# A Mamba mixer, cross attention and FFN on eight cores: new order of calls on four engines, q copies and output scales moved

## The chip, the cores and the metric

One Trainium2 chip, all eight cores, each with one batch entry. The metric is the device time of the slowest core in microseconds (us), lower is better. Only float32 inputs and outputs occur.

## The reference

A pre-norm decoder layer with three blocks; `x` is (8, 112, 1024), the context (8, 375, 1024).

```python
h = x * rsqrt(mean(x * x) + EPS) * norm_w            # x is layernormed ahead of this
proj = einsum('bsd,od->bso', h, in_proj_w)           # 1024 -> 18560: gate, hid, B, C, dt
hBC = silu(causal_conv(hBC, conv_w, conv_b))         # 4 taps
dt = softplus(dt + dt_bias)
# 128 heads of 64 in 8 groups of 16; one chunk of 128 (112 steps and a pad)
M = einsum('bcihn,bcjhn->bcijh', Ch, Bh) * exp(segsum(A * dt))
y = einsum('bcijh,bcjhp->bcihp', M, hid * dt) + Dp * hid
yg = y * silu(gate)
y = yg * rsqrt(mean over its group (yg * yg) + EPS) * gnorm_w
x = x + (residual + einsum('bsd,od->bso', y, out_proj_w))
...
x = x + softmax(ln(x) @ ctx.T) @ ctx                 # cross attention, keys are the values
...
xf = ln(x)
routing = softmax(xf @ gate_w.T)                     # 8 experts
out = xf * (routing @ in_channel_scale) @ sign(weight).T * (routing @ out_channel_scale) + bias
x = x + out
```

## The kernel before, in words

The weights are streamed. They lie in HBM as units of 128 x 2048 floats (1 MB): unit 0 is the dt projection, then group by group the in-projection in nine units (slot 0: B and C; slots 1 to 4: hid in two halves of 512 columns, each in two halves of the contraction; slots 5 to 8: gate, likewise), and in slots 9 to 12 of the next group the out-projection of the group before (`unit_of`, L65). Group 0 has slots 0 to 8 only, the ninth step ("group 8") only the last four. That is 105 units, then the context and four FFN units. SyncE's queue (L274) starts each unit's transfer as soon as its place in a ring of eight is free.

Precision: a float32 product is made of three products in a faster float format. ScalarE rounds a unit to `w_hi` ("high half", `split_hi`, L734), VectorE computes the rest `w_lo` ("low half", `split_lo`, L1028), and PE multiplies h_hi by w_hi, h_lo by w_hi and h_hi by w_lo (`split_products`, L398). ScalarE runs five units ahead of PE, VectorE three. The first four units and the unit in slot 8 of each group are plain ("whole", L74): PE multiplies them in float32, with no split (L413).

Around each group's projections stands its state-space work, an assembly line over four engines:
- `evict` (ScalarE) copies a projection out of PSUM, `turn_pre` (PE) transposes it, `tap0` (ScalarE) and `taps` (VectorE) do the convolution, `silu` (ScalarE) closes it. Three batches (B and C, hid low, hid high): `(g, 0)` to `(g, 2)`.
- `cb` (PE) multiplies C by B, `cb_copy` (VectorE) copies it; `back` (PE) turns hid back to rows of time, `hid_evict` (ScalarE) copies it out.
- `seg` (PE) builds the exponents of four heads with masks that POOL loads (`load_seg`), `decay_exp` (ScalarE) takes exp, `decay_cb` (VectorE) multiplies by C B; four blocks a group. `y_product` (PE) multiplies by hid, half a group at a time.
- the skip product (POOL, L365) is D times hid; `y_add` and `y_gate` (VectorE), `gate_silu` and `square` (ScalarE), `group_scale` (POOL), `norm` (ScalarE) finish y; `turn_y` (PE), `y_high` (ScalarE), `y_low` (VectorE) make it the operand of the out-projection.

Every engine runs its calls strictly in the order in which they are written, and waits on semaphores at each. The order of the calls is written out by hand for each engine: a start (group 0), a loop over groups 1 to 6, and the last group (L563 for PE, L880 for ScalarE, L1204 for VectorE). `slot(g, i)` stands in each list for the unit in that slot: its matmuls on PE, the high half of the unit five further on ScalarE, the low half of the unit three further on VectorE.

Behind the last unit come the tail's steps: `centre` on VectorE, ten matmuls whose result nobody reads (`keep_warm`, L386), transposes of q, `q_high` (L872) and the q low halves, the scores (L672), softmax, the product with the context (L684), a layernorm, the router, input scales (L708), the FFN (L724) with `out_scales` (L650), and the stores. ScalarE signs the four FFN units (`split_hi(N_MIX)` and on, L756).

Of the kernel before, what the change touches and what calls it, by code (L numbers as in the profile page):

```python
# [18 lines left out]
HEADS, HP, G = 128, 64, 8  # L19
# [30 lines left out]
WARM_LN1, WARM_SOFTMAX, WARM_LN2, WARM_LOGITS, WARM_ROUTE = 10, 6, 7, 4, 1  # L50
# [33 lines left out]
def build(nc, x_d, w_d, par_d, gn_d, nw_d, rows_d, const32, seg_r0, seg_l0, ctx_t, ctx_n, gate_d, scales_d,  # L84
# [6 lines left out]
    with ExitStack() as ctx:  # L91
# [213 lines left out]
        def _(pool):  # L305
# [46 lines left out]
            for g in range(G):  # L352
                if g:
                    group_scale(g - 1)
                if g + 1 < G:
                    load_seg(g + 1)
                for h in range(2):

                    pool.wait_ge(hid_ev, 2 * g + h + 1)
                    if g:  # L360
# [5 lines left out]
                        .then_inc(skip_done, 1)  # L366

# [12 lines left out]
        def _(pe):  # L380
# [188 lines left out]
            slot(0, 3)  # L569
            slot(0, 4)  # L570
            turn_pre(0, 1)
            cb(0)
            slot(0, 5)
            back(0, 0)
            turn_pre(0, 2)
            slot(0, 6)
            slot(0, 7)
            slot(0, 8)
            for g in range(1, G - 1):
                slot(g, 0)  # L580
                back(g - 1, 1)
                seg(g - 1, 0)
                slot(g, 1)
                turn_pre(g, 0)
                seg(g - 1, 1)
                slot(g, 2)
                seg(g - 1, 2)
                y_product(g - 1, 0)
                seg(g - 1, 3)
                slot(g, 3)  # L590
                slot(g, 4)
                turn_pre(g, 1)
                y_product(g - 1, 1)
                slot(g, 5)
                slot(g, 6)
                slot(g, 7)
                cb(g)
                turn_pre(g, 2)
                turn_y(g - 1, 0)
                slot(g, 8)  # L600
                turn_y(g - 1, 1)
                slot(g, 9)
                slot(g, 10)
                slot(g, 11)
                back(g, 0)
                slot(g, 12)

            seg(G - 2, 0)
            slot(G - 1, 0)
            back(G - 2, 1)  # L610
            seg(G - 2, 1)
            turn_pre(G - 1, 0)
            slot(G - 1, 1)
            slot(G - 1, 2)
            seg(G - 2, 2)
            y_product(G - 2, 0)
            seg(G - 2, 3)
            slot(G - 1, 3)
            slot(G - 1, 4)
            y_product(G - 2, 1)  # L620
            cb(G - 1)
            turn_pre(G - 1, 1)
            slot(G - 1, 5)
            seg(G - 1, 0)
            slot(G - 1, 6)
            seg(G - 1, 1)
# [3 lines left out]
            slot(G - 1, 7)  # L630
            turn_y(G - 2, 1)
            slot(G - 1, 8)
            back(G - 1, 0)
            seg(G - 1, 3)
            slot(G - 1, 9)
            slot(G - 1, 10)
            back(G - 1, 1)
            y_product(G - 1, 0)
# [72 lines left out]
            out_scales(0)  # L711
            for f in range(N_FFN):
# [16 lines left out]
                if f == 0:  # L729
# [3 lines left out]
        def _(act):  # L733
# [155 lines left out]
            split_hi(5)  # L889
            silu(0, 0)  # L890
            slot(0, 0)
            slot(0, 1)
            evict(0, 1)
            tap0(0, 1)
            slot(0, 2)
            evict(0, 2)
            silu(0, 1)
            slot(0, 3)
            slot(0, 4)
            tap0(0, 2)  # L900
            slot(0, 5)
            hid_evict(0, 0)
            gate_silu(0, 0)
            gate_silu(0, 1)
            slot(0, 6)
            silu(0, 2)
            slot(0, 7)
            evict(1, 0)
            slot(0, 8)
            decay_exp(0, 0)  # L910
            hid_evict(0, 1)
            tap0(1, 0)
            decay_exp(0, 1)
            for g in range(1, G - 1):
# [3 lines left out]
                slot(g, 2)  # L918
                decay_exp(g - 1, 3)
                silu(g, 0)  # L920
                evict(g, 1)
                slot(g, 3)
                evict(g, 2)
                tap0(g, 1)
# [5 lines left out]
                norm(g - 1, 1)  # L930
                slot(g, 6)
                y_high(g - 1, 0)
                tap0(g, 2)
                slot(g, 7)
                slot(g, 8)
                silu(g, 1)
                y_high(g - 1, 1)
                slot(g, 9)
                slot(g, 10)
                slot(g, 11)  # L940
                gate_silu(g, 0)
                gate_silu(g, 1)
                slot(g, 12)
# [495 lines left out]
```

## Time and profile before

| | us |
|---|---|
| times of two runs | 440.9, 449.74 (median 445.32) |
| profiled execution | 440.16 |
| its span, slowest core (0) | 438.4 |
| spans of the other cores | 432.0 to 437.7 |
| PE busy | 402.4 (92%) |
| VectorE (DVE), ScalarE (ACT), POOL busy | 356.6, 330.5, 61.3 |
| moved by DMA | 120.66 MB, mean 275 GB/s |

How to read the rows further down. A line of stretches gives its start and end, its length, then for PE, PE's weight load, DVE, ACT and POOL the busy us and the number of instructions, then PE's granted clock (1.00 is 2.4 GHz, 0.50 is 1.2 GHz), the DMA share and GB/s. A wait line gives the engine and line that waited, whom it waited for, the us in total, how many times, the longest. A chain line and a timeline line begin with the start and the duration; what stands in brackets is the idle time ahead of it and who ended it. In the line of the clock each digit is a 40th of the span, in tenths.

### The profile page before, as it was taken

To read this page: it belongs to the slowest core of one execution; us is meant where nothing else is said; L and a number is where in the kernel's file an instruction comes from. 1 tells how busy PE (TensorE), PEld (TensorE's weight loads), DVE (VectorE), ACT (ScalarE), POOL (GpSimd) and SP (SyncE) were. 2 spreads that over 40 slices of the span, in tenths; PEclk is the share of its full clock that TensorE was granted. 3 is DMA by queue.
4 is the path that set the end of the run, shared out by engine and by line. 5 is a ranking of instruction groups with operands and counts; after the bars stand their busy time and mean duration, and the time that the engine had idled before them with its cause. 6 is when DMAs were issued, how large, how long until landed. Compare 5 with 4: busy or idle time off the path is not lost.

```text
span 438.4 us, 6444 instructions; the slowest of 8 cores (432.0 to 438.4 us)
## 1 busy us (share of the span) xinstructions
PE 402.4 (92%) x2312; PEld 301.9 (69%) x2312; DVE 356.6 (81%) x530; ACT 330.5 (75%) x428; POOL 61.3 (14%) x75
## 2 busy tenths in 40 slices
PE   4769798899999999999999999999999999867996
PEld 3526565667876787677768776877687767756755
DVE  3327968999899989998999899989999979962442
ACT  2337758898799879997999799979999898804420
POOL 1101101100050005001500150015001303210100
PEclk9896898999999999999999999999999999996977
DMA  8999999959998999899989998999899978891001
GB/s 162 318 323 327 310 339 339 332 201 264 327 332 327 268 336 341 306 292 330 329 301 298 332 331 299 304 321 339 296 291 329 338 278 256 214 259 77 0 0 43
DMA packets 18130, 120.66 MB, mean 275 GB/s; under 512 B 2541, under 2 KB 3262, under 8 KB 4021
## 3 DMA queue, kind: packets, MB, share of 16 engines
q1 hardware_dynamic: 17202, 118.83, 83.5%
q0 software_dynamic: 896, 1.41, 1.5%
q8 instruction: 19, 0.31, 0.3%
q14 instruction: 13, 0.11, 0.1%
HBM read 119.59 MB, written 0.63 MB: 274 GB/s over the span
## 4 chain that ended last, share of the span: by engine, by line
PE 60%; DMA 12%; issue 9%; DVE 9%; POOL 4%; ACT 4%; SPq 2%; POOLq 0%; DVEq 0%; ACTq 0%
PE proj L402 28%; PE acc L445 13%; DMA raw<-in_w 12%; PE proj L413 5%; PE y_ps L532 3%; POOL skip L365 3%; DVE w_lo L1039 2%; PE acc L724 2%; PE seg_ps L518 1%; PE proj L672 1%; ACT w_hi L758 1%; DVE conv L1145 1%; DVE decay L1159 1%; DVE w_lo L1043 1%; DVE y L1168 1%
## 5 line engine op out<-in xcount | busy, mean ns | idle before, releaser
L1043 DVE TENSOR_TENSOR w_lo<-raw,w_hi 128x2048 fp32r<-128x2048 f32 x61 | 140.0, 2342 | 10.3 <-ACT w_hi L758 10.3
L758 ACT CAST w_hi<-raw 128x2048 fp32r<-128x2048 f32 x61 | 115.5, 1920 | 12.5 <-DMA raw<-in_w 12.5
L402 PE MATMUL proj<-w_hi,h_hi 128*112 128x512 f32 (+1 forms) x272 | 107.9, 397 | 5.6 <-DVE w_lo L1043 5.6
L402 PE MATMUL proj<-w_lo,h_hi 128*112 128x512 f32 (+1 forms) x272 | 103.1, 379 | 0.0
L402 PE MATMUL proj<-w_hi,h_lo 128*112 128x512 f32 (+1 forms) x272 | 103.0, 379 | 0.0
L1039 DVE SCALAR_TENSOR_TENSOR w_lo<-raw,gnw,w_hi 128x1024 fp32r<-128x1024 f32 x64 | 79.4, 1292 | 2.3 <-ACT w_hi L752 2.3
L752 ACT ACTIVATE w_hi<-raw,gnw 128x1024 fp32r<-128x1024 f32 x64 | 69.8, 1149 | 0.9 <-DMA raw<-in_w 0.9
L1145 DVE SCALAR_TENSOR_TENSOR conv<-t_pre,par,conv 128x111 f32<-128x111 f32 (+2 forms) x240 | 59.6, 324 | 8.3 <-ACT conv L792 8.3
L402 PEld LDWEIGHTS proj<-w_hi,h_hi 128*112 128x112 f32 x272 | 48.6, 179 | 19.5 <-issue 6.1
L402 PEld LDWEIGHTS proj<-w_lo,h_hi 128*112 128x112 f32 x272 | 48.5, 178 | 12.9
L402 PEld LDWEIGHTS proj<-w_hi,h_lo 128*112 128x112 f32 x272 | 48.8, 179 | 11.9 <-issue 0.3
L413 PE MATMUL proj<-raw,h_all 128*112 128x512 f32 (+2 forms) x112 | 43.2, 535 | 3.1 <-DMA raw<-in_w 2.4
L445 PE MATMUL acc<-w_hi,y_hi 128*112 128x512 f32 x112 | 45.3, 404 | 0.0
L445 PE MATMUL acc<-w_lo,y_hi 128*112 128x512 f32 x112 | 44.1, 393 | 0.0
L445 PE MATMUL acc<-w_hi,y_lo 128*112 128x512 f32 x112 | 44.0, 393 | 0.0
L792 ACT ACTIVATE conv<-t_pre,par 128x112 f32<-128x112 f32 x80 | 29.5, 446 | 18.1 <-PE t_pre L383 17.6
L365 POOL TENSOR_TENSOR skip<-hid,rows 112x512 f32<-112x512 f32 x16 | 35.1, 2212 | 15.5 <-ACT hid L806 15.4
L346 POOL DMA_DIRECT2D seg_r<-cs_pos x8 | 5.3, 666 | 224.6 <-PE seg_ps L518 218.0
L413 PEld LDWEIGHTS proj<-raw,h_all 128*112 128x112 f32 x112 | 19.1, 187 | 20.0 <-issue 15.2
L1159 DVE TENSOR_TENSOR decay<-decay,g_cb 112x448 f32<-112x448 f32 x32 | 19.4, 627 | 10.1 <-ACT decay L815 10.1
L445 PEld LDWEIGHTS acc<-w_lo,y_hi 128*112 128x112 f32 x112 | 19.5, 174 | 6.5
L445 PEld LDWEIGHTS acc<-w_hi,y_lo 128*112 128x112 f32 x112 | 19.5, 174 | 5.6
(191 smaller groups left out, 491.6 us busy)
## 6 DMA issues: line engine op xcount, KB each, us to landing
raw<-in_w SPq DMA_DIRECT2D x108, 1024.0 KB, 16.1
raw<-in_ctx_t SPq DMA_DIRECT2D x1, 1504.0 KB, 11.0
raw<-in_ctx_n SPq DMA_DIRECT2D x1, 1500.0 KB
raw<-in_w SPq DMA_DIRECT2D x1, 512.0 KB, 9.1
decay<-in_x SPq DMA_DIRECT2D x1, 448.0 KB, 4.3
hid<-in_norm_w SPq DMA_DIRECT2D x1, 448.0 KB, 6.4
hid<-in_ffn_bias POOLq DMA_DIRECT2D x1, 448.0 KB, 11.8
seg_r<-in_seg_r POOLq DMA_DIRECT2D x1, 444.5 KB, 9.8
```

Source lines behind the costliest of these rows:

```text
L365: nc.gpsimd.tensor_tensor(*by_head, rows[:, 2, heads].unsqueeze(2).broadcast_to([S, HPH, HP]), ALU.mult)\
L402: mm = pe.matmul(dst, l[:, k, :], w(u)[:, cols(j)], start=first and j == 0 and n == 0, stop=last and j == len(k_tiles) - 1 and n == 2)
L413: mm = pe.matmul(proj[c % 2][0:S, 0:width], h_all[:, k, :], raw_slot(u)[:, j * width:(j + 1) * width], start=(first and j == 0), stop=(las ...
L445: mm = pe.matmul(bank[0:S, 0:hi - lo], l[:, k, :], w(u)[:, n * D + lo:n * D + hi], start=(g in (0, G - 1) and k == 0 and m == 0), stop=(g ...
L532: mm = pe.matmul(y_ps[lo:hi, n * HP:(n + 1) * HP], decay[:, head, lo:hi], hid[:, head * HP:(head + 1) * HP], start=True, stop=True)
L752: a = nc.scalar.activation(hi_of(u)[:, n * D:(n + 1) * D], raw_slot(u)[:, n * D:(n + 1) * D], ACT.Copy, scale=gnw[:, t:t + 1])
L758: nc.scalar.copy(hi_of(u)[:], raw_slot(u)).then_inc(hi_done, 1)
L792: nc.scalar.activation(conv[:, c, :], turned(t_pre)[:, c - lo, :], ACT.Identity, bias=w[:, CONV:CONV + 1], scale=w[:, CONV - 1:CONV]).then ...
L1039: a = stt(lo_of(u)[:, c], raw_slot(u)[:, c], gnw[:, t:t + 1], hi_of(u)[:, c].bitcast(F32), ALU.mult, ALU.subtract)
L1043: tt(lo_of(u)[:], raw_slot(u), hi_of(u)[:].bitcast(F32), ALU.subtract).then_inc(lo_done, 1)
L1145: stt(conv[:, c, n:S], turned(t_pre)[:, c - lo, 0:S - n], w, conv[:, c, n:S], ALU.mult, ALU.add)\
L1159: tt(d, d, g_cb[:].unsqueeze(1).broadcast_to([S, HB, S]), ALU.mult).then_inc(m_done, 1)
```

## The change

The changed kernel computes the same with the same instructions, apart from 8 more warm matmuls and the table loads that another order on ScalarE brings. Its parts:

1. `WARM_LN1` goes from 10 to 18: the matmuls that keep PE going behind the last out-projection unit.
2. On POOL, `load_seg(g + 1)` moves from ahead of the two skip products of group g to behind them.
3. The lists of PE, ScalarE and VectorE get another order. Groups 1 and 2 are now written out call by call, the loop runs over groups 3 to 6, and the last group has its own list as before.
4. On ScalarE the three q copies move ahead of the sign of the first FFN unit.
5. On PE the two output scale products, before one ahead of FFN unit 0 and one behind it, both move behind FFN unit 1.

The first four units and the unit in slot 8 of a group are plain in both kernels.

```diff
-WARM_LN1, WARM_SOFTMAX, WARM_LN2, WARM_LOGITS, WARM_ROUTE = 10, 6, 7, 4, 1
+WARM_LN1, WARM_SOFTMAX, WARM_LN2, WARM_LOGITS, WARM_ROUTE = 18, 6, 7, 4, 1
...
                 if g:
                     group_scale(g - 1)
-                if g + 1 < G:
-                    load_seg(g + 1)
                 for h in range(2):
...
+                if g + 1 < G:
+                    load_seg(g + 1)
...
-            out_scales(0)
             for f in range(N_FFN):
...
-                if f == 0:
+                if f == 1:
+                    out_scales(0)
                     out_scales(1)
...
             ctx_high(0)
             ctx_high(1)
-            split_hi(N_MIX)
             q_high(0)
             q_high(1)
             q_high(2)
+            split_hi(N_MIX)
             split_hi(N_MIX + 1)
```

PE's list of group 0, and the calls behind it up to unit 12, before:

```python
slot(0, 2); slot(0, 3); slot(0, 4); turn_pre(0, 1); cb(0); slot(0, 5); back(0, 0)
turn_pre(0, 2); slot(0, 6); slot(0, 7); slot(0, 8)
slot(1, 0); back(0, 1); seg(0, 0); slot(1, 1); turn_pre(1, 0); seg(0, 1); slot(1, 2)
```

and after:

```python
slot(0, 2); slot(0, 3); turn_pre(0, 1); slot(0, 4); slot(0, 5); cb(0); slot(0, 6); turn_pre(0, 2)
slot(0, 7); slot(0, 8)
slot(1, 0); back(0, 0); seg(0, 0); slot(1, 1); seg(0, 1); slot(1, 2)
```

The loop's lists of PE and VectorE, from the masks of group g - 1 to its second y product, before:

```python
# PE
slot(g, 0); back(g - 1, 1); seg(g - 1, 0); slot(g, 1); turn_pre(g, 0); seg(g - 1, 1); slot(g, 2)
seg(g - 1, 2); y_product(g - 1, 0); seg(g - 1, 3); slot(g, 3); slot(g, 4); turn_pre(g, 1); y_product(g - 1, 1)
# VectorE
slot(g, 0); slot(g, 1); decay_cb(g - 1, 0); decay_cb(g - 1, 1); taps(g, 0); slot(g, 2); slot(g, 3)
decay_cb(g - 1, 2); decay_cb(g - 1, 3); y_add(g - 1, 0); slot(g, 4); y_gate(g - 1, 0); y_add(g - 1, 1)
```

and after:

```python
# PE
seg(g - 1, 0); slot(g, 0); slot(g, 1); back(g - 1, 1); seg(g - 1, 1); turn_pre(g, 0); slot(g, 2)
seg(g - 1, 2); slot(g, 3); seg(g - 1, 3); y_product(g - 1, 0); slot(g, 4); turn_pre(g, 1); y_product(g - 1, 1)
# VectorE
slot(g, 0); slot(g, 1); decay_cb(g - 1, 0); taps(g, 0); decay_cb(g - 1, 1); slot(g, 2)
y_add(g - 1, 0); decay_cb(g - 1, 2); decay_cb(g - 1, 3); slot(g, 3); y_add(g - 1, 1); y_gate(g - 1, 0)
```

ScalarE's instructions in group 0, from unit 8's high half on, before (L758 is a high half, L777 `evict`, L792 `tap0`, L798 `silu`, L806 `hid_evict`, L824 `gate_silu`):

```order
18 L758 CAST w_hi<-raw 128x2048
19 L777 COPY pre<-proj 112x512
20 L798 ACTIVATE conv<-conv 128x448
21 L758 CAST w_hi<-raw 128x2048
22 L792 ACTIVATE conv<-t_pre,par 128x112 x4
23 L758 CAST w_hi<-raw 128x2048
24 L806 COPY hid<-t_mix 112x512
25 L824 ACTIVATE gate<-proj 112x512 x2
26 L758 CAST w_hi<-raw 128x2048
```

and after (the same calls have L812, L831, L846, L852, L860 and L878):

```order
18 L831 COPY pre<-proj 112x512
19 L812 CAST w_hi<-raw 128x2048
20 L846 ACTIVATE conv<-t_pre,par 128x112 x4
21 L878 ACTIVATE gate<-proj 112x512
22 L812 CAST w_hi<-raw 128x2048 x2
23 L852 ACTIVATE conv<-conv 128x448
24 L812 CAST w_hi<-raw 128x2048
25 L852 ACTIVATE conv<-conv 128x448
26 L878 ACTIVATE gate<-proj 112x512
```

The high halves of units 10, 11 and 12 are rows 21, 23 and 26 before, rows 22 and 24 after; the second gate silu, which needs PE's unit 9, was ahead of unit 12's high half and is now behind it.

ScalarE in the tail, before (L870 context high halves, L756 signs, L876 q copies, L1001 softmax exp):

```order
252 L870 CAST w_hi<-raw 128x1880
253 L870 CAST w_hi<-raw 128x1128
254 L756 ACTIVATE w_hi<-raw 128x2048
255 L876 CAST y_hi<-t_pre 128x224
256 L876 CAST y_hi<-y_ps 128x224
257 L876 CAST y_hi<-t_mix 128x448
258 L756 ACTIVATE w_hi<-raw 128x2048
259 L1001 ACTIVATE gate,small<-proj,small 112x375
```

and after (L924, L810, L930, L1127):

```order
268 L924 CAST w_hi<-raw 128x1880
269 L924 CAST w_hi<-raw 128x1128
270 L930 CAST y_hi<-t_pre 128x224
271 L930 CAST y_hi<-y_ps 128x224
272 L930 CAST y_hi<-t_mix 128x448
273 L810 ACTIVATE w_hi<-raw 128x2048 x2
274 L1127 ACT_TABLE_LOAD
275 L1127 ACTIVATE gate,small<-proj,small 112x375
```

The three q copies moved ahead of the first sign, the first two signs stand together, and the exp has a table load in front of it.

POOL around a group, as a piece of the difference (L346 and L348 load the masks, L365 and L363 are the skip products, L318 to L322 the group's scale):

```order
 L346 DMA seg_r<-cs_pos 3x16x112
 L348 DMA seg_l<-cs_neg 12x4x112
-L365 TENSOR_TENSOR skip<-hid,rows 112x512 x2
 L318 TENSOR_TENSOR small<-small 112x1
 L320 TENSOR_SCALAR small<-small 112x1
 L322 TENSOR_TENSOR small<-small 112x1
+L363 TENSOR_TENSOR skip<-hid,rows 112x512 x2
```

The two skip products of a group now stand ahead of the two loads for the next one.

## Rows read from the trace of the kernel before

**Rows 1.** The page: PE's busy time, and its granted clock in 40 slices.
```profile
PE 402.4 (92%) x2312; PEld 301.9 (69%) x2312; DVE 356.6 (81%) x530; ACT 330.5 (75%) x428; POOL 61.3 (14%) x75
PEclk9896898999999999999999999999999999996977
```

**Rows 2.** Stretches of core 0: the fill, one steady group.
```profile
29.00:81.90 52.90, 42.85 (x200) 30.34 (x200) 41.60 (x59) 39.78 (x45) 5.54 (x8) 0.87 1.00 334
...
212.51:256.02 43.51, 43.14 (x261) 32.38 (x261) 40.60 (x57) 39.06 (x51) 7.25 (x8) 1.00 0.95 315
```

**Rows 3.** Waits of PE, whole span.
```profile
PE proj L402 <- DVE w_lo L1043: 5.6, 2, 5.0
...
PE y_ps L532 <- DVE y L1168: 2.9, 6, 1.4
...
PE t_mix L507 <- ACT conv L798: 2.3, 1, 2.3
```

**Rows 4.** The chain that ended last, in the fill and behind it: start, us.
```profile
33.56 8.68 PE proj L402 x24
...
49.44 7.36 PE proj L402 x24
...
83.88 8.54 PE proj L402 x36
93.38 3.44 PE proj L413 x8
```

**Rows 5.** Timeline of ScalarE in the fill.
```profile
48.75 1.90 ACT L758 CAST w_hi<-raw 128x2048 fp32r<-128x2048 f32 x1 [0.96 <-DMA raw<-in_w]
...
52.48 1.92 ACT L758 CAST w_hi<-raw 128x2048 fp32r<-128x2048 f32 x1 [0.47 <-DMA raw<-in_w]
...
60.27 0.60 ACT L824 ACTIVATE gate<-proj 112x512 f32<-112x512 f32 x1 [4.90 <-PE proj L413]
```

**Rows 6.** Skip products (ns min/median/max), VectorE beside them, and the mask loads.
```profile
L365 POOL TENSOR_TENSOR skip<-hid,rows x16: 1033/1430/4078, 76.7 to 367.2; 112x512 f32<-112x512 f32 x16
...
L1043 DVE TENSOR_TENSOR w_lo<-raw,w_hi x2: 2281/3479/4677, 72.5 to 76.3; 128x2048 fp32r<-128x2048 f32 x2
...
253.88 1.15 DVE L1159 TENSOR_TENSOR decay<-decay,g_cb 112x448 f32<-112x448 f32 x2
256.02 0.69 DVE L1168 TENSOR_TENSOR y<-y_ps,skip 112x512 f32<-112x512 f32 x1 [0.99 <-issue]
...
DMA to landing us min/median/max: 6.1/6.4/9.8
```

**Rows 7.** Timelines in the tail: PE's q transposes and scores, ScalarE's sign and exp.
```profile
390.84 0.41 PE L383 MATMUL t_pre<-const,y 112*128 112x112 f32 x2 [0.97 <-DVE y L1060]
...
391.28 0.56 PE L383 MATMUL t_mix<-const,y 112*128 112x112 f32 x4
396.82 0.63 PE L672 MATMUL proj<-w_hi,y_hi 128*112 128x376 f32 x1 [4.98 <-DVE y_lo L1304]
...
394.11 1.91 ACT L756 ACTIVATE w_hi<-raw 128x2048 fp32r<-128x2048 f32 x1 [11.42 <-DMA raw<-in_w]
...
404.17 0.66 ACT L1001 ACTIVATE gate<-proj,small 112x375 f32<-112x375 f32 x1 [5.43 <-DVE small L1310]
```

**Rows 8.** ScalarE's table loads at one line: count, busy us, mean ns.
```profile
L815 ACT ACT_TABLE_LOAD x9 | 11.5, 1283 | 0.2
```

**Rows 9.** The second FFN transfer: start of its issue, and us to its landing.
```profile
L298 SPq DMA_DIRECT2D raw<-in_w x1: 352/352/352, 375.4 to 375.4; - x1
...
DMA to landing us min/median/max: 21.1/21.1/21.1
```

**Rows 10.** One stretch of core 0 in the FFN.
```profile
422.00:430.00 8.00, 8.00 (x25) 5.31 (x25) 1.54 (x2) 1.02 (x2) 0.00 (x0) 0.50 0.01 2
```

**Rows 11.** Stretches of core 3 in the FFN.
```profile
418.00:422.00 4.00, 4.00 (x14) 2.37 (x12) 3.06 (x5) 1.48 (x3) 0.00 (x0) 0.72 0.00 0
422.00:430.00 8.00, 7.68 (x44) 5.65 (x42) 2.04 (x4) 0.69 (x1) 0.00 (x0) 0.93 0.01 2
```

More of the change, by code:

```diff
@@ L630, in _ @@
             slot(G - 1, 7)
+            seg(G - 1, 3)
+            slot(G - 1, 8)
+            slot(G - 1, 9)
+            back(G - 1, 0)
             turn_y(G - 2, 1)
[L632 to L635, printed above, removed]
             slot(G - 1, 10)
+            y_product(G - 1, 0)
             back(G - 1, 1)
-            y_product(G - 1, 0)
             slot(G - 1, 11)
@@ L892, in _ @@
             slot(0, 1)
-            evict(0, 1)
             tap0(0, 1)
+            evict(0, 2)
             slot(0, 2)
-            evict(0, 2)
-            silu(0, 1)
[L898 to L904, printed above, removed]
+            slot(0, 3)
+            tap0(0, 2)
+            gate_silu(0, 0)
+            slot(0, 4)
+            slot(0, 5)
+            silu(0, 1)
@@ L905, in _ @@
             slot(0, 6)
             silu(0, 2)
+            gate_silu(0, 1)
             slot(0, 7)
+            decay_exp(0, 0)
+            slot(0, 8)
             evict(1, 0)
-            slot(0, 8)
-            decay_exp(0, 0)
+            decay_exp(0, 1)
+            hid_evict(0, 0)
+            slot(1, 0)
             hid_evict(0, 1)
+            evict(1, 1)
             tap0(1, 0)
-            decay_exp(0, 1)
-            for g in range(1, G - 1):
+            decay_exp(0, 2)
+            slot(1, 1)
@@ new lines, in _ @@
+            slot(1, 2)
+            decay_exp(0, 3)
+            square(0, 0)
+            silu(1, 0)
+            slot(1, 3)
+            evict(1, 2)
+            tap0(1, 1)
+            slot(1, 4)
+            square(0, 1)
+            slot(1, 5)
+            norm(0, 0)
+            silu(1, 1)
+            norm(0, 1)
+            y_high(0, 0)
+            slot(1, 6)
+            slot(1, 7)
+            tap0(1, 2)
+            slot(1, 8)
+            y_high(0, 1)
+            gate_silu(1, 0)
+            slot(1, 9)
@@ new lines, in _ @@
+            decay_exp(1, 0)
+            gate_silu(1, 1)
+            hid_evict(1, 0)
+            slot(1, 10)
+            slot(1, 11)
+            silu(1, 2)
+            evict(2, 0)
+            decay_exp(1, 1)
+            slot(1, 12)
+            slot(2, 0)
+            tap0(2, 0)
+            hid_evict(1, 1)
+            decay_exp(1, 2)
+            slot(2, 1)
+            evict(2, 1)
+            decay_exp(1, 3)
+            slot(2, 2)
+            silu(2, 0)
+            evict(2, 2)
+            tap0(2, 1)
@@ new lines, in _ @@
+            slot(2, 3)
+            slot(2, 4)
+            square(1, 0)
+            square(1, 1)
+            norm(1, 0)
+            slot(2, 5)
+            y_high(1, 0)
+            norm(1, 1)
+            slot(2, 6)
+            y_high(1, 1)
+            silu(2, 1)
+            slot(2, 7)
+            tap0(2, 2)
+            slot(2, 8)
+            slot(2, 9)
+            gate_silu(2, 0)
+            gate_silu(2, 1)
+            silu(2, 2)
+            slot(2, 10)
+            hid_evict(2, 0)
@@ L915, in _ @@
+            slot(2, 11)
+            decay_exp(2, 0)
+            slot(2, 12)
+            evict(3, 0)
+            decay_exp(2, 1)
+            hid_evict(2, 1)
+            tap0(3, 0)
+            for g in range(3, G - 1):
                 slot(g, 0)
@@ L930, in _ @@
                 norm(g - 1, 1)
+                y_high(g - 1, 0)
                 slot(g, 6)
-                y_high(g - 1, 0)
+                slot(g, 7)
                 tap0(g, 2)
-                slot(g, 7)
+                silu(g, 1)
                 slot(g, 8)
-                silu(g, 1)
                 y_high(g - 1, 1)
+                gate_silu(g, 0)
+                gate_silu(g, 1)
                 slot(g, 9)
```

263 lines of the change are left out of this document (185 added, 78 removed).

## The prediction, made before the changed kernel was run

> **What bounds the kernel now.** I read the page's first parts, then the stages, then PE's waits. [rows 1]: PE is busy 92% of a span of 438.4 us, and the line of its granted clock shows where it is not at full speed: the first seven slices and the last four. [rows 2] show two kinds of stage. In a steady group (43.51 us) PE is busy 43.14 us at a clock of 1.00, so at most 0.37 us of a group is idle. From 29 to 81.9 us, the fill, it is busy 42.85 of 52.9 us at a mean clock of 0.87, while the DMA share is 1.00. The tail's part comes from its own rows below. The waits [rows 3]: 5.0 us on the first split unit, 2.3 us in which transposes wait for ScalarE's silu, and six short ones on VectorE's y add (2.9 us in all, the longest in the fill, about 0.3 in a steady group). So the group loop has little to give; an order of calls can pay in the fill and in the tail.
>
> **The fill.** A split unit is 2.85 us of PE (8.54 us for 36 matmuls), a plain one 3.44; 24 matmuls behind an idle stretch took 8.68 us and 7.36 us instead of 5.7 [rows 4]. A high half on ScalarE is 1.90 us [rows 5], a low half on VectorE 2.28 [rows 6]. ScalarE waited for the landings of units 10 and 11, at 48.75 and 52.48 us [rows 5]; at 334 GB/s [rows 2] a unit of 1.05 MB takes 3.14 us, so I put unit 12 at 55.6 and each later one 3.14 us on.
> What holds it up before: PE's `back(0, 0)` stands ahead of units 7 to 9 and waits for a silu, and `gate_silu(0, 1)` stands ahead of the high half of unit 12: ScalarE was idle 4.90 us, until 60.27, for PE's plain unit 9 [rows 5], while unit 12 lay there from about 55.6.
> I walk through the new order with these durations. Unit 4 starts at 33.56 as before (same split, same landing), at half clock until 39.1. Transposes of (0, 1) to 39.6, unit 5 to 42.5, unit 6 (low half ready at 41.0) to 45.4, unit 7 (low half 43.3) to 48.4, transposes of (0, 2) to 48.8, unit 8 to 51.6, unit 9 to 55.0. Unit 10 landed at 48.75; its high half, behind one tap and one gate silu, is done at 52.8, its low half, behind the taps of (0, 2), at 55.9. So PE waits 0.9 us and begins unit 10 at 55.9; before it was right behind the silu's release, 60.25. From there PE begins unit 11 at 59.3, 12 at 62.8, 13 at 67.8, 14 at 70.8, 15 at 73.6; `y_product(0, 1)` ends at 78.1 and unit 17 at 83.7; before it ended at 92.4 (the third of the units from 83.88) [rows 4]. That is 8.7 us; walked on to the first unit of group 2, at 100.6, some 0.6 is lost again to ScalarE's norms. I take 7.5, since each hand-over costs up to 0.1 us that I left out. Ends: 0, if another wait of that length takes the place, and 9.4 (idle of the stage 10.0 and clock 0.13 x 52.9 = 6.9, less 4.5 and 3.0 for the first wait and its slow clock, which stay).
>
> **The groups.** POOL's two skip products stood behind `load_seg(g + 1)`, which waits for `seg(g, 3)`, so they came just ahead of the y add that reads them; the longest took 4.07 us, of which the shortest, 1.03, is its own time, and VectorE then waited 0.99 us for them [rows 6]. Now they go as soon as `hid` is there. PE's 0.3 us in each of groups 2 to 6 goes: 1.5 us. The loads, issued at once behind `seg(g, 3)`, still are: only in the last group are they wanted sooner, 8.2 us behind that matmul by my walk, where they took 6.4 us to land (median), 9.8 at worst [rows 6], behind 1.2 us of issue. That is 0 to 3 us of PE wait; I take 0. The edit's own risk is VectorE: beside a skip product one low half took 4.68 us instead of 2.28 [rows 6]. Two of these are 4.8 us in a group in which VectorE is idle 43.5 - 40.6 = 2.9 us [rows 2]. Ends for the groups: 1.9 us lost in each of six (11 in all), or 0.37 gained in each.
> The Trainium skill (GPSIMD Engine Reference, key points) says that GpSimd shares its SBUF interfaces with VectorE and contends with instructions that have two SBUF inputs. That speaks against this edit, since a low half has two; the 4.07 and the 4.68 us above agree with it, and by it at its worst the sum would be 11.4 us higher.
> ScalarE reloads its table (1.28 us, [rows 8]) twice more in group 1; it is idle 43.5 - 39.1 = 4.4 us in a group [rows 2], which hides that.
> In the last group PE gains about 2.4 us by the same walk, but `ctx_low` and the last adds follow on VectorE straight behind the low halves, and VectorE's work is the same; 0.7 us come through (ends 0 and 2.4).
>
> **The tail.** Before, the sign of the first FFN unit stood ahead of the q copies. PE began to turn y at 390.84 and was through at 391.8, ScalarE waited for the transfer until 394.11, the copies came behind its 1.9 us, PE began the scores at 396.82 behind 4.98 us of idle, at half clock, and the softmax exp began at 404.17 [rows 7]. Now: copies at 391.8, first scores at 392.2. PE is idle 0.5 us, so I take full clock: 24 products of 376 columns, 24 x 0.237 x 376/512 = 4.2 us, to 396.4; maximum and scale 0.8 us, 397.2. What is late next is ScalarE: the sign of unit 0 from 394.1 to 396.0, then of unit 1, whose transfer was issued at 375.4 and took 21.1 us, to 396.5 [rows 9]. That sign ends at 398.4. And the table loaded last is now that of silu, so the exp needs a load, 1.28 us [rows 8]: 399.7 instead of 404.17, so 4.5 us. Ends: 2.5 if the transfers land 2 us later than that, 7.0 if they do not hold it. The 18 warm matmuls (0.2 us each, 3.6) end about when y is there; at worst they hold the turns up by 1.2.
> The output scales are two fp32 products over 8 rows, one ahead of FFN unit 0 and one behind it; now both stand behind unit 1. That is no work less. But core 0 had a clock of 0.50 from 422 to 430, through most of the four units [rows 10], while core 3 had 0.72 for the 4 us ahead and then 0.93 [rows 11]. With the thin products later, the dense ones follow each other from the start, and I expect one short slow stretch as on core 3: core 0 lost 4.0 us, core 3 1.1 + 0.6. The phase may stay bad on some core, so I take 2.0; ends 0 and 5.
>
> **The sum**, against the profiled execution (440.16 us, of which the span is 438.4): fill 7.5, groups 1.5, last group 0.7, exp 4.5, FFN 2.0, together 16.2: 424.0 us. The two times shown for before are 440.9 and 449.74, median 445.32; the profiled execution is like the lower one, and the forecast is for such.
>
> **The rivals.**
> 1. *The stream takes the fill's gain back.* PE is then three units behind the landings, and DMA moved 315 GB/s in a steady group at a share of 0.95 [rows 2]. If that is what the cores get together, PE stays at the landings and ScalarE's in-order waits for them show: half of the 7.5 and the groups' 1.5 are lost, 429 to 431. For it: a share near 1. Against: 334 GB/s held through the fill. 18%.
> 2. *The tail stays held by the transfers and the clock*: 2.5 for the exp and nothing for the FFN, 428. 8%.
> 3. *The waits only change places*: for each that goes another in-order engine gives one back, and only the q copies stay, 436 to 438. 7%.
> 4. *Slower: VectorE stalls behind the y add.* In the new loop `y_add(g - 1, 0)` stands ahead of `decay_cb` 2 and 3 and of the low halves behind them. PE needs both products 3.2 us behind `y_product(g - 1, 0)`, and VectorE needs 0.69 + 1.15 = 1.84 us for them [rows 6]: a margin of 1.4 us. If a skip product takes 2.4 us ahead of them and the low halves behind are late as well, PE is idle 2.4 us, and after 2.3 us of idle 24 matmuls lost 1.7 us to the clock [rows 3, 4]: 4.1 us in each of six groups is 25 us, and 424 becomes 449. It decides from 2.7 us lost in each group. 5%.
> The forecast has 62%, from 418 to 430.
>
> **Range and chances.** The forecast's own range with rivals 1 and 2 makes 416 to 435. Faster by over 2% (about what a measurement of this kernel tells from no change), below 431.4 us: the forecast, rival 2 and more than half of rival 1, 0.80. Within 2%: 0.15. Slower: 0.05.
>
> **What would show it.** Fill: unit 10 begins on PE near 56 us and the first unit of group 2 near 101; wrong if PE waits 2 us or more between 34 and 80. Groups: a period of 43.2 us, the skip products no longer in the chain; wrong if low halves have a higher mean and PE's idle exceeds 0.4 us. Tail: q copies within 1 us of the turns, scores in 4.2 us, the exp 9 us behind y with a table load ahead of it. FFN: no core with 8 us at 0.50. The forecast as a whole is wrong if a group takes over 44 us or if group 2 begins at 106 us or later.

## The result, and the profile after

Eleven executions of the changed kernel took 427.07 us in the median, ten of the kernel before beside them 448.41 us; the ratio of the two is 0.967 (95% interval 0.962 to 0.973). In some executions, whatever the kernel, the cores of one die show a lower granted clock and take some per cent longer; every ratio here leaves those executions out, and where a profile caught one, only its other cores are read. The profiled execution of the changed kernel took 425.28 us with a span of 423.4 us (slowest core 3; the eight spans are 417.6 to 423.4), 14.9 us less than the profiled one of before (by the spans 15.0). The forecast was 424.0.

The page of after, its first parts: busy time of PE, VectorE (DVE), ScalarE (ACT) and POOL, and the granted clock in 40 slices.
```profile
PE 395.8 (93%) x2320; PEld 298.0 (70%) x2320; DVE 358.4 (85%) x530; ACT 332.4 (79%) x430; POOL 79.4 (19%) x75
...
PEclk9997999989999999999999999999999999999889
```
PE has the same work as in [rows 1] (8 matmuls more, all warm ones), yet is busy 6.6 us less. Most of that is clock: the mean granted clock is 0.980 on core 3, and was 0.961 on core 0 before. The last four digits of its line, 6977 before, read 9889 now, and the dip to 6 at its start is gone; some 1.3 us of the 6.6 lie in the groups, at full clock. POOL is busy 18 us more with the same instructions; more on that below.

Stretches of core 3: the fill from 29 us on, one steady group, and two stretches of the tail. The columns are those of [rows 2].
```profile
29.00:75.80 46.80, 41.39 (x214) 30.27 (x214) 41.02 (x62) 38.92 (x43) 9.91 (x8) 0.93 1.00 335
188.88:231.76 42.88, 42.88 (x263) 32.34 (x262) 41.36 (x58) 38.90 (x51) 9.40 (x7) 1.00 0.97 319
392.00:396.00 4.00, 3.65 (x9) 2.75 (x10) 0.83 (x2) 3.90 (x3) 0.00 (x0) 0.58 0.00 0
...
412.00:416.00 4.00, 4.00 (x19) 2.57 (x17) 0.00 (x0) 0.69 (x1) 0.00 (x0) 0.86 0.01 4
```
The fill's clock is 0.93 instead of 0.87. A steady group takes 42.88 us instead of 43.51, and PE has no idle time left in it. The third line, 0.58, is new and was not forecast: it is the product with the context. In the FFN, where core 0 had 8 us at 0.50 [rows 10], core 3 has 0.86.

The starts that the fill is read by, unit 10 and the first unit of group 2, on core 0 of before:
```profile
59.67 0.68 PE L402 MATMUL proj<-w_hi,h_hi 128*112 128x256 f32 x1
...
108.58 0.28 PE L402 MATMUL proj<-w_hi,h_hi 128*112 128x256 f32 x1
```
and on core 3 of after:
```profile
54.84 0.34 PE L402 MATMUL proj<-w_hi,h_hi 128*112 128x256 f32 x1 [0.22 <-DVE w_lo L1169]
...
102.81 0.44 PE L402 MATMUL proj<-w_hi,h_hi 128*112 128x256 f32 x1
```

Waits of PE, whole span.
```profile
PE proj L402 <- DVE w_lo L1169: 6.6, 3, 5.9
PE seg_ps L560 <- DMA const<-in_const: 5.8, 1, 5.8
PE proj L732 <- ACT gate L1127: 3.1, 1, 3.1
PE proj L413 <- DMA raw<-in_w: 2.8, 2, 2.1
PE y_ps L383 <- ACT y L890: 1.8, 1, 1.8
```
The waits on the y add and on the silu of [rows 3] are gone; the first wait of 5.9 us for the first split unit stays, as forecast, and so does that for a constant before everything. New are 3.1 us for the exponential (L1127) in the tail and 1.8 us for a group norm (L890) in the fill.

The fill behind unit 17, timeline of core 3.
```profile
81.37 2.47 DVE L1165 SCALAR_TENSOR_TENSOR w_lo<-raw,gnw,w_hi 128x1024 fp32r<-128x1024 f32 x2
81.45 2.82 POOL L322 TENSOR_TENSOR small<-small 112x1 f32<-112x1 f32 x1
...
84.30 0.72 ACT L890 ACTIVATE y<-y,small 112x512 f32<-112x512 f32 x1 [1.42 <-POOL small L322]
...
85.08 0.74 PE L383 MATMUL y_ps<-const,y 112*128 112x112 f32 x4 [1.85 <-ACT y L890]
...
85.61 5.20 PE L413 MATMUL proj<-raw,h_all 128*112 128x512 f32 x8
```
POOL's last step of the norm, on 112 numbers, took 2.82 us; it began with VectorE's two low halves (2.47 us together) and ended 0.4 us behind them. ScalarE's norm waited for it, PE's transposes for the norm, and the plain unit behind them took 5.20 us. On six of the other cores the same POOL step took 0.56 us, on core 7 it took 2.95; the plain unit took 3.60 on all seven. Core 7 waited 1.80 us in the same place and lost nothing to the clock, so the idle time alone does not decide that.

ScalarE in the tail, core 3.
```profile
381.70 0.35 ACT L930 CAST y_hi<-t_pre 128x224 fp32r<-128x224 f32 x1 [9.06 <-PE t_pre L383]
...
384.74 1.92 ACT L810 ACTIVATE w_hi<-raw 128x2048 fp32r<-128x2048 f32 x1 [1.92 <-DMA raw<-in_w]
387.21 1.91 ACT L810 ACTIVATE w_hi<-raw 128x2048 fp32r<-128x2048 f32 x1 [0.55 <-DMA raw<-in_w]
389.14 1.28 ACT L1127 ACT_TABLE_LOAD   x1
390.43 0.66 ACT L1127 ACTIVATE gate<-proj,small 112x375 f32<-112x375 f32 x1
```
And PE beside it:
```profile
381.25 0.41 PE L383 MATMUL t_pre<-const,y 112*128 112x112 f32 x2 [0.64 <-DVE y L1186]
...
382.62 0.40 PE L726 MATMUL proj<-w_hi,y_hi 128*112 128x376 f32 x1 [0.37 <-DVE y_lo L1484]
...
386.77 1.38 PE L389 MATMUL seg_ps<-h_hi 128*112 128x448 f32 x6
391.24 0.58 PE L732 MATMUL proj<-const,gate 112*125 112x112 f32 x3 [3.09 <-ACT gate L1127]
392.35 2.68 PE L738 MATMUL y_ps<-raw,gate 125*112 125x256 f32 x6 [0.53 <-ACT gate L1130]
394.82 2.06 PE L738 MATMUL seg_ps<-raw,gate 125*112 125x256 f32 x6
396.71 1.46 PE L738 MATMUL proj<-raw,gate 125*112 125x256 f32 x6
```
The q copies come with the turns, the scores follow 1.4 us behind the first turn instead of 6.0 [rows 7] and last 4.15 us. Then PE has done its six warm matmuls and is idle for 3.09 us, since the exponential waits for two signs, a landing each, and a table load. The product with the context, four quarters of six matmuls, takes 1.46 us a quarter at full clock; its first quarter took 2.68 and its second 2.06.

**Where 15.0 us went**, slowest core of each (core 0 before, core 3 after), by milestones of the two timelines (`y` is the start of VectorE's last step of the layernorm ahead of the attention): start of group 2, 5.8 us earlier; the five groups behind it, 217.7 us before and 214.4 now, 3.3; last group to `y`, 0.55; `y` to the exponential, 13.87 to 9.72, 4.15; exponential to the last addition of the attention, 7.39 to 9.08, so 1.7 lost; end of the input scales to PE's last product, 14.40 to 11.47, 2.9. The sum is 15.0.

### The profile page after: what moved, and what is told of

Its sections match the earlier page's. It is cut to its first block, busy times and chain, and to the rows that moved or that the text cites. A ratio compares the mean times of both kernels' runs of the same rounds, so it can differ in the third digit from the quotient of the medians.

```text
span 423.4 us, 6462 instructions; the slowest of 8 cores (417.6 to 423.4 us)
## 1 busy us (share of the span) xinstructions
PE 395.8 (93%) x2320; PEld 298.0 (70%) x2320; DVE 358.4 (85%) x530; ACT 332.4 (79%) x430; POOL 79.4 (19%) x75
## 4 chain that ended last, share of the span: by engine, by line
PE 72%; DMA 13%; DVE 6%; ACT 4%; issue 2%; SPq 2%; POOL 1%; DVEq 0%; ACTq 0%; POOLq 0%
PE proj L402 33%; PE acc L445 18%; DMA raw<-in_w 13%; PE proj L413 7%; PE y_ps L532 4%; DVE w_lo L1169 2%; PE t_pre L383 2%; PE acc L777 2%; PE t_mix L507 2%; PE y_ps L383 1%; PE seg_ps L518 1%; SPq L288 1%; DVE conv L1271 1%; POOL small L322 1%; PE y_ps L738 1%
## 5 line engine op out<-in xcount | busy, mean ns | idle before, releaser
L812 ACT CAST w_hi<-raw 128x2048 fp32r<-128x2048 f32 x61 | 115.8, 1924 | 8.3 <-DMA raw<-in_w 8.3
L402 PE MATMUL proj<-w_hi,h_hi 128*112 128x512 f32 (+1 forms) x272 | 106.7, 392 | 6.6 <-DVE w_lo L1169 6.6
L402 PE MATMUL proj<-w_lo,h_hi 128*112 128x512 f32 (+1 forms) x272 | 101.5, 373 | 0.0
L402 PE MATMUL proj<-w_hi,h_lo 128*112 128x512 f32 (+1 forms) x272 | 101.2, 372 | 0.0
L363 POOL TENSOR_TENSOR skip<-hid,rows 112x512 f32<-112x512 f32 x16 | 51.6, 3226 | 172.5 <-ACT hid L860 172.4
L1165 DVE SCALAR_TENSOR_TENSOR w_lo<-raw,gnw,w_hi 128x1024 fp32r<-128x1024 f32 x64 | 78.2, 1278 | 0.1
L806 ACT ACTIVATE w_hi<-raw,gnw 128x1024 fp32r<-128x1024 f32 x64 | 69.6, 1151 | 0.0
L402 PEld LDWEIGHTS proj<-w_hi,h_lo 128*112 128x112 f32 x272 | 48.0, 176 | 10.4
L846 ACT ACTIVATE conv<-t_pre,par 128x112 f32<-128x112 f32 x80 | 29.5, 447 | 13.9 <-PE t_pre L383 13.9
L445 PEld LDWEIGHTS acc<-w_hi,y_hi 128*112 128x112 f32 x112 | 19.5, 174 | 6.2 <-issue 0.7
L1285 DVE TENSOR_TENSOR decay<-decay,g_cb 112x448 f32<-112x448 f32 x32 | 20.5, 652 | 2.1 <-ACT decay L869 2.0
## 6 DMA issues: line engine op xcount, KB each, us to landing
raw<-in_w SPq DMA_DIRECT2D x108, 1024.0 KB, 14.4
seg_r<-in_seg_r POOLq DMA_DIRECT2D x1, 444.5 KB, 10.1
```

The lines of the kernel that those rows point to most:

```text
L363: nc.gpsimd.tensor_tensor(*by_head, rows[:, 2, heads].unsqueeze(2).broadcast_to([S, HPH, HP]), ALU.mult)\
L402: mm = pe.matmul(dst, l[:, k, :], w(u)[:, cols(j)], start=first and j == 0 and n == 0, stop=last and j == len(k_tiles) - 1 and n == 2)
L445: mm = pe.matmul(bank[0:S, 0:hi - lo], l[:, k, :], w(u)[:, n * D + lo:n * D + hi], start=(g in (0, G - 1) and k == 0 and m == 0), stop=(g ...
L806: a = nc.scalar.activation(hi_of(u)[:, n * D:(n + 1) * D], raw_slot(u)[:, n * D:(n + 1) * D], ACT.Copy, scale=gnw[:, t:t + 1])
L812: nc.scalar.copy(hi_of(u)[:], raw_slot(u)).then_inc(hi_done, 1)
L846: nc.scalar.activation(conv[:, c, :], turned(t_pre)[:, c - lo, :], ACT.Identity, bias=w[:, CONV:CONV + 1], scale=w[:, CONV - 1:CONV]).then ...
```

## The experiments

Below, "y to exp", "exp to attention" and "FFN" are the last three stretches of that list. In before they are 11.6 to 14.1, 7.4 and 11.3 to 14.4 us over the eight cores; in after 9.05 to 10.24, 7.4 to 10.4, and 9.9 to 11.5. Group 2 begins at 106.2 to 108.6 before and at 99.4 to 102.8 after.

### The new lists of the fill alone

Into the kernel before go the changed calls of groups 0 to 2 on the engines; the loop behind them, POOL and the tail stay.
```diff
             slot(0, 7)
             slot(0, 8)
-            for g in range(1, G - 1):
+            slot(1, 0)
+            back(0, 0)
+            seg(0, 0)
+            slot(1, 1)
...
+            for g in range(3, G - 1):
```


> The kernel before with only the new lists of groups 0 to 2 (PE, ScalarE, VectorE); loop, last group, POOL and tail as before. Theory A (the fill's waits were the loss, and PE keeps the lead): unit 10 begins near 55 us, group 2 near 103 to 104 instead of 108.7, and the time falls by 5 to 6 us, ratio 0.987. Theory B (the stream takes it back): group 2 begins as early, but the lead at the first unit of the last group is under 3 us, ratio 0.993 or more.

The whole time says little (median of five 452.36 us, 449.72 beside it; the lowest of each are 435.8 and 439.58). On cores 0, 1, 4 and 5 group 1 begins at 54.1 to 55.6 us, group 2 at 100.4 to 101.6, and group 7 at 319.5 to 320.7, against 323.9 to 326.2 before. So the lists alone bring the fill's whole gain, and five groups later most of it is still there: 6.7 us at group 2 and 5.3 at group 7, by the medians of the cores. The 1.4 us go in the first two periods, 44.2 and 44.3 us, where the new lists meet the old POOL order (with the new one these two are 42.7 and 43.1 in after); behind them the periods are the old 43.5, so the stream of transfers takes nothing back. That is theory A.

### POOL's mask loads behind the skip products, alone

```diff
-                if g + 1 < G:
-                    load_seg(g + 1)
                 for h in range(2):
...
+                if g + 1 < G:
+                    load_seg(g + 1)
```


> The kernel before with only the mask loads behind the skip products on POOL. Theory A (skip products ahead of the y add are PE's wait in a group): the period falls from 43.5 to 43.2 us, the time by 1.5 to 2 us, ratio 0.996. Theory B (the period's gain of 0.6 us in the changed kernel comes from the new lists of the loop): period 43.5, ratio 1.00.

Ratio 0.989 (0.982 to 0.996). The period on cores 0, 1, 4 and 5 is 43.2 us in nearly every group, where before has 43.51 and after 42.88: half of what a group gained is POOL's, and PE's other 0.3 us comes with the new order of the loop, as the next run shows from the other side. The periods account for some 2 us; the ratio stands for 4.7 us, with an interval from 1.6 to 7.8, and no run shows that more than the 2 are there.

### The same loads back ahead of the products, in the changed kernel

The edit is the one above, reversed, in the changed kernel.

> The changed kernel with the mask loads ahead of the skip products again. Theory A (the new lists need the early skip products, since the y add now stands ahead of two decay products and of low halves): period 44 us or more instead of 42.88, 6 to 10 us slower than the changed kernel. Theory B (the lists alone make the period): period 43.2 at most, 1 to 2 us slower.

Ratio 0.978 (0.970 to 0.987) against 0.967 (0.962 to 0.973): about 4.5 us worse in the middle, with intervals that just overlap. One of PE's waits there (us in all, times, longest):
```profile
PE y_ps L532 <- DVE decay L1285: 4.8, 7, 1.6
```
POOL's products in the same run, as a group (busy us, mean ns, idle ahead):
```profile
L365 POOL TENSOR_TENSOR skip<-hid,rows 112x512 f32<-112x512 f32 x16 | 17.4, 1112 | 21.0 <-ACT hid L860 20.9
```
In the changed kernel the same line of POOL reads (ns min/median/max):
```profile
L363 POOL TENSOR_TENSOR skip<-hid,rows x16: 1035/2259/6366, 64.6 to 361.2; 112x512 f32<-112x512 f32 x16
```
With the loads ahead, every product is short (1.11 us in the mean) and late, and PE waits once in each of seven groups behind VectorE's decay. With the loads behind, products take up to 6.37 us and nobody waits for them. The period is 43.2 to 43.4 us behind a first one of 44.3, so neither theory met it; POOL's place is worth 0.3 us of a group in either setting, and 1.6 of the first. Between the two slowest cores of the profiles, 5.9 us apart, the five groups are worth 3.0 and the last group 0.8. The remaining 2.4 are in the tail, where PE waits 5.2 us for the exponential behind a transfer; nothing in this edit touches that.

### q copies ahead of the first sign, alone

```diff
-WARM_LN1, WARM_SOFTMAX, WARM_LN2, WARM_LOGITS, WARM_ROUTE = 10, 6, 7, 4, 1
+WARM_LN1, WARM_SOFTMAX, WARM_LN2, WARM_LOGITS, WARM_ROUTE = 18, 6, 7, 4, 1
...
-            split_hi(N_MIX)
             q_high(0)
             q_high(1)
             q_high(2)
+            split_hi(N_MIX)
```


> The kernel before with only the q copies ahead of the first FFN sign, and 18 warm matmuls. Theory A (ScalarE's order held the copies): scores start within 1.5 us of the turns at full clock, and since here the exp table is still loaded the exp comes 11 us or less behind the first half of y instead of 13.9; time 3 to 5 us less, ratio 0.991. Theory B (the exp is held by the second FFN transfer): exp 9 to 10 us behind y, but PE's idle ahead of the context product brings half clock there, and 1 to 2 us of the gain are lost again; both can be seen in the trace: PE's idle ahead of the transposes of the weights, and the clock in the context product.

Ratio 0.987 (0.982 to 0.992): somewhat more than theory A expected. The edit takes along the 18 warm matmuls. y to exp is 7.5 us on six cores (9.2 and 8.4 on the others), exp to attention 7.4 on all. ScalarE on core 1:
```profile
394.47 3.72 ACT L756 ACTIVATE w_hi<-raw 128x2048 fp32r<-128x2048 f32 x2
399.60 0.66 ACT L1001 ACTIVATE gate<-proj,small 112x375 f32<-112x375 f32 x1 [1.41 <-DVE small L1310]
```
Here the signs do not wait for their transfers, which landed 1.6 and 3.9 us behind y on this core (4.0 and 6.5 on core 3 of after), no table load follows them, and the exponential waits for VectorE's scale. So this edit alone leaves a better tail than the whole change does: in the changed kernel it is worth 4.15 us less 1.7, here its ratio is 5.8 of 440 us. No run parts the order from the 8 more warm matmuls here, where the scores end behind the signs. On core 6 PE idled 2.18 us ahead of the product with the context and that product still took 7.37 us: an idle stretch of this length does not always bring the half clock.

### The output scales behind the second FFN unit, alone

```diff
-            out_scales(0)
...
-                if f == 0:
+                if f == 1:
+                    out_scales(0)
                     out_scales(1)
```


> The kernel before with only the two output scale products behind FFN unit 1. Theory A (thin products hold the clock down): from the end of the input scale products to PE's last matmul 11 to 12 us on every core, instead of 11.5 to 14.4; slowest core 2 to 3 us less, ratio 0.994. Theory B (the phase of the clock decides): cores with 14 us are left, ratio 1.00.

The whole time says nothing (median 452.26). On cores 2 to 7 the FFN takes 9.9 us on four cores and 11.4 to 11.5 on two, where before has 11.3 to 14.4: the values of after. The phase of the clock, theory B, plays its part too, and what sets it no run shows: with the old order of the scales, two cores each took only 9.7 to 9.8 us in the runs with the fill's lists alone and with the q copies alone. Over all profiles the 24 cores with the old order have a mean of 12.26 us and at most 14.4, the 70 with the new one 10.75 and at most 12.3. So the edit is worth 1.5 us in the mean and 2.1 at the slow end; the 2.9 between core 0 of before and core 3 of after are more than it brings.

### The second sign behind the copy of the probabilities

```diff
             split_hi(N_MIX)
-            split_hi(N_MIX + 1)
...
             nc.scalar.copy(prob_t.rearrange("p c i -> p (c i)"), proj[1][0:LC, 0:CK * S]).then_inc(pt_copied, 1)
+            split_hi(N_MIX + 1)
             split_hi(N_MIX + 2)
```


> The changed kernel with the sign of the second FFN unit behind the copy of the transposed weights instead of ahead of the exp. Theory A (ScalarE's wait for the second transfer and that sign hold the exp, and PE's idle then brings the slow clock in the context product): exp at most 8 us behind y instead of 9 to 10, the context product 7.4 us on every core instead of up to 10.4, time 3 to 4 us less than the changed kernel, ratio to before near 0.958. Theory B (the table load of 1.28 us is what matters): exp 1 us earlier at most, product unchanged, 1 us less.

Ratio 0.962 (0.957 to 0.966); the slowest span is 421.5 us instead of 423.4. y to exp is 7.1 to 7.2 us on seven cores, so theory A's wait was the cost; exp to attention is 7.39 on seven and 10.42 on core 0, where the exponential still came late (8.35).

### 22 warm matmuls instead of 6 behind the scores

```diff
-WARM_LN1, WARM_SOFTMAX, WARM_LN2, WARM_LOGITS, WARM_ROUTE = 18, 6, 7, 4, 1
+WARM_LN1, WARM_SOFTMAX, WARM_LN2, WARM_LOGITS, WARM_ROUTE = 18, 22, 7, 4, 1
```


> The changed kernel with 22 instead of 6 warm matmuls behind the scores. Theory A (the clock falls in PE's idle of some 3 us ahead of the exp): the context product takes 7.4 us on every core instead of 7.4 to 10.4, exp unchanged, 2 to 3 us less than the changed kernel, ratio to before 0.961. Theory B (the clock there does not depend on that idle): product as before, and the warm matmuls cost up to 1 us.

Ratio 0.970 (0.962 to 0.978). exp to attention is 7.39 us on all eight cores, though the exponential is as late as in after (9.6 to 10.4 us behind y); the slowest span is 419.8 instead of 423.4. The same stretch of core 6, and one of core 5 of after, whose exp to attention is 10.42:
```profile
388.00:396.00 8.00, 7.47 (x37) 6.05 (x36) 3.07 (x8) 5.23 (x6) 0.00 (x0) 1.00 0.06 22
```
```profile
388.00:396.00 8.00, 6.87 (x18) 5.05 (x19) 1.66 (x5) 4.59 (x5) 0.00 (x0) 0.57 0.03 13
```
So the up to 3.0 us of the product with the context are the clock behind PE's idle time, and nothing in the product itself. How much is lost does not follow the length of the idle time alone: over the cores of after it is 2.4 to 3.6 us, and core 4 with 2.39 lost nothing where core 2 with 2.45 lost 1.7. The interval of the whole time is too wide to show the gain there, and the 0.961 expected lies just outside it.

### Turning y later in group 1

To give the late norm of the fill more time in the changed kernel, PE's first turn of y goes behind a plain unit.
```diff
-            turn_y(0, 0)
             slot(1, 8)
+            turn_y(0, 0)
```


> The changed kernel with PE's first turn of y of group 0 behind the plain unit of group 1. Theory A (PE's wait of 1.85 us for the norm, behind a POOL instruction that took 2.82 us beside a low half, and the slow clock after it are what the fill lost against the forecast): the plain unit takes 3.44 us instead of 4.99, group 2 begins 1 to 2 us earlier than the changed kernel's 99.4 to 102.8. Theory B (the wait only moves behind the plain unit, to the first out-projection unit): group 2 as before, within 0.5 us.

No ratio came of it. The plain unit took 3.60 us on core 7, the slowest, but PE waits elsewhere:
```profile
PE acc L445 <- DVE y_lo L1304: 2.4, 2, 1.4
```
Group 2 begins at 102.2 to 104.0 us, later than in after (99.4 to 102.8). Moving the reader only moved the wait, as theory B says, and cost 2 to 3 us besides, which neither theory has; my theory that this turn is badly placed fell. What stays is the POOL step that takes 2.8 us on some cores.

### Both at once in the tail

The second sign behind the copy, and 14 warm matmuls behind the scores.

> The changed kernel with the second sign of the FFN weights behind the copy of the probabilities, and 14 warm matmuls instead of 6 behind the scores. Theory (the two costs of the changed tail are separate: ScalarE's exponential behind the second FFN transfer, and the clock of the product with the context after an idle TensorE): both go, exponential 7.1 us behind y and last product 7.4 us behind the exponential on every core, the one core included on which the late sign alone left 10.4; slowest core's span 417 to 420 against 421.5 with the late sign alone, time 420 to 423 us, ratio to the kernel before 0.955 to 0.963. Rival (the warm matmuls stand in the way of the transposes, now that the exponential comes early): the last product 8 us or more behind the exponential on cores that had 7.39, spans no shorter than with the late sign alone.

Ratio 0.960 (0.955 to 0.965). The rival came true on four cores: where the exponential came 7.1 us behind y, exp to attention rose to 8.26 us, so with the exponential early 14 warm matmuls are in the way, by 0.9 us. Neither theory covers core 3, the slowest at 422.8 us, with 11.36 us from y to exp:
```profile
379.82 0.35 ACT L930 CAST y_hi<-t_pre 128x224 fp32r<-128x224 f32 x1 [9.06 <-PE t_pre L383]
...
386.97 1.91 ACT L810 ACTIVATE w_hi<-raw 128x2048 fp32r<-128x2048 f32 x1 [6.02 <-DMA raw<-in_w]
388.90 1.28 ACT L1126 ACT_TABLE_LOAD   x1
390.19 0.66 ACT L1126 ACTIVATE gate<-proj,small 112x375 f32<-112x375 f32 x1
```
The first FFN transfer, issued at 360.5, took 26.5 us to land there, where it took 20.3 to 23.2 on the other seven. The one sign left ahead holds the exponential as the two did.

### Ten warm matmuls instead of 18 ahead of the q transposes

The edit sets the first number of that line back to 10.

> The changed kernel with 10 warm matmuls instead of 18 in the first normalization. My forecast put nothing on the 8 more. If they do nothing, group 1 begins at 54 to 55 us on every core, as in the changed kernel (54.1 to 55.1), and the time stays within 1 us of it (about 427). If they keep the clock up for the first units, group 1 begins 1 to 3 us later and the early stretch shows a granted clock below full speed.

Here I named the wrong place: these matmuls stand in the layernorm ahead of the q transposes, far behind group 1, so that what I expected of group 1 could tell nothing. Ratio 0.967 (0.963 to 0.971), as the changed kernel's. On core 1 PE was idle 2.24 us ahead of the turns instead of 0.64 on core 3 of after, and its first products of the scores took 0.53 instead of 0.33 us; y to exp is 8.8 to 10.1 us all the same, since the signs end later than the scores. As long as they do, the 8 matmuls bring nothing that shows.

### Both signs behind the copy

```diff
             q_high(2)
-            split_hi(N_MIX)
-            split_hi(N_MIX + 1)
...
             nc.scalar.copy(prob_t.rearrange("p c i -> p (c i)"), proj[1][0:LC, 0:CK * S]).then_inc(pt_copied, 1)
+            split_hi(N_MIX)
+            split_hi(N_MIX + 1)
             split_hi(N_MIX + 2)
```


> The changed kernel with both of the first two FFN signs behind the copy of the probabilities, and the 6 warm matmuls as they were. Theory (in the changed kernel the exponential waits for whichever FFN transfer a sign ahead of it waits for; core 3 of the last run had 11.4 us with one sign left ahead): no core waits for a transfer there any more, the exponential stands 7.0 to 7.5 us behind y on all eight cores, the last product 7.4 us behind the exponential, slowest core's span 417 to 421, ratio to the kernel before 0.956 to 0.963. Rival (four signs behind the copy, 7.7 us, now hold ScalarE when the next normalization or the FFN wants it): the last product or the input scales come 1 us or more later than in the run with one sign left ahead, and the time is back at 424 or more.

Median 417.62 us, ratio 0.952 (0.946 to 0.957), the best of all. ScalarE on its slowest core, 6:
```profile
379.46 1.28 ACT L1123 ACT_TABLE_LOAD   x1
384.43 0.66 ACT L1123 ACTIVATE gate<-proj,small 112x375 f32<-112x375 f32 x1 [3.68 <-DVE small L1488]
...
386.19 7.31 ACT L810 ACTIVATE w_hi<-raw 128x2048 fp32r<-128x2048 f32 x4
394.28 0.53 ACT L1133 COPY conv<-t_pre 128x448 f32<-128x448 f32 x1 [0.78 <-PE t_pre L383]
```
On all eight cores y to exp is 7.08 to 7.12 us and exp to attention 7.38 to 7.40, as the theory had it. The table load now runs while the scores do, and the four signs fit ahead of the next copy with 0.78 us to spare. Against the changed kernel that is 18.8 less 14.5 = 4.3 us on the slowest core. The ratios are 1.6% apart, some 7 us; the rest is that groups begin about 2 us sooner here (group 7 at 312.2 to 314.7 instead of 313.8 to 317.2), in code that this edit doesn't touch. I don't count that as the edit's.

## Why the prediction was right, and where it was not

The time (424.0 against 425.28) and the ratio (0.963 against 0.967) came out, but two terms were off by nearly 2 us in opposite directions, and one loss was missing from the sum.

- **Fill, 7.5; measured 5.8.** The walk held: unit 10 begins on PE at 54.8 us (forecast 55.9; before 59.7, where the prediction read 60.25), unit 17 ends at 82.7 (83.7, before 92.4), and group 2 begins at 99.4 to 101.7 us on seven cores, where the walk gave 100.6. The step that was too small is "some 0.6 is lost again to ScalarE's norms": on the slowest core it is PE's 1.85 us behind POOL's 2.82 us step, and 1.6 us (5.20 less 3.60) of clock in the plain unit behind it. One core of eight had both.
- **Groups, 1.5; measured 3.3.** I gave the whole of PE's idle time as 0.3 us and ended at 0.37; the period fell by 0.63. The two experiments on POOL's order give 0.3 to it and 0.3 to the new order of the loop. The 0.37 us of idle time, which I had as the end of the term, went entirely; the other 0.26 lay in PE's busy time (43.14 to 42.88), on which I put nothing; what it was stays open.
- **VectorE beside POOL.** The contention that the prediction took from the Trainium skill (GPSIMD Engine Reference, key points) was priced at up to 11.4 us. The trace agrees that they collide: the skip products went from 1.43 to 2.26 us in the median, and one low half in a group took 3.13 us instead of 2.28. But over all, VectorE's low halves kept their mean (2.342 before, 2.353 us now) and PE waited for neither; none of that loss came. Rival 4's place, the second y product, has no wait at all now.
- **Last group, 0.7; measured 0.55.** PE has no wait on the mask loads there, as taken.
- **Exponential, 4.5; measured 4.15.** What is late next was named rightly: the second landing, its sign, then the table load. Full clock for the scores held (4.15 us for them; forecast 4.2).
- **Missing from the sum: 1.7 us (3.0 on three cores) in the product with the context.** I let the exponential wait for two signs and did not ask what PE does meanwhile. It runs out of warm matmuls, idles for 3 us, and the next products start at half clock. The run with 22 warm matmuls, in which that loss is gone from every core, shows it.
- **FFN, 2.0; measured 2.9.** The clock was the mechanism, and the single edit shows the same values. Core 0 of before stood at the worst of its range, so 2.9 is in part luck; between the slowest FFN of each order, 14.4 and 12.3 us, lie 2.1.
- **Rivals.** 1 (the stream takes it back) fell: with the fill's lists alone the later periods are those of before, and in the changed kernel they are shorter. 2 held for a part, in the 1.7 us. 3 held in two places (norm, exponential), but not as the whole. 4 did not occur.

The forecast's error of 1.2 us is thus what is left of -1.7, +1.8, -1.7 and +0.9, with smaller ones. That it is so small is luck: the terms missed by more than it does.

## What to carry to other kernels

Where a step in an in-order queue waits for a transfer, everything behind it inherits that landing: put such steps behind the short chain that others wait for, not one place on. When a wait stays in a forecast, ask what the matmul engine does during it, and price the clock of what follows. And a long instruction on a side engine costs little until somebody waits for it; its place in the queue decides that, not its length. Last, a total that comes out says nothing of its terms: check each of them.

## What the runs showed of the hardware that was not expected

- POOL and VectorE: a POOL product of 112 x 512 takes 1.03 us at its shortest and up to 6.37 us beside low halves of VectorE in after; a POOL step on 112 x 1 takes 0.56 us, or 2.82 and 2.95 beside two low halves. A product that begins inside a low half can stay unfinished over the two behind it. In a steady group of after, core 3:
```profile
187.37 9.73 DVE L1169 TENSOR_TENSOR w_lo<-raw,w_hi 128x2048 fp32r<-128x2048 f32 x4
189.15 5.81 POOL L363 TENSOR_TENSOR skip<-hid,rows 112x512 f32<-112x512 f32 x1 [19.67 <-ACT hid L860]
```
  The product began in the first of four low halves, lay over the second and third, which kept their 2.28 us, and ended 0.98 us into the fourth, which took 3.13. So one long product cost VectorE 0.85 us, less than the product's own 1.03.
- Six products with the context take 1.46 us at full clock and 2.68 behind 3.09 us of idle and three small transposes on core 3.
- A table load goes ahead of the instruction that needs it without waiting for that instruction's inputs: in the last run it started at 379.46, and ScalarE was then idle for 3.68 us before the exponential. It costs nothing there, and 1.28 us behind a late sign.
- The first FFN transfer of 1 MB landed 20.3 to 26.5 us from its issue on the eight cores of one execution, the run with both edits in the tail. With a sign that waits for it ahead of the exponential, y to exp was 11.36 us on the core of the 26.5, and 7.1 to 8.2 on the others.
